# Prologue order, checks in seven pieces, three gather slots and earlier finishes in a graph layer

## The edit

- The load that gives the first entry of each tile of dst takes whole rows of 128 entries. The loads of dst and src rows go behind x on SyncE's queue. GpSimd gathers the near tiles before it casts those rows, and the starts are found one chunk earlier. The turned keys are copied by VectorE, the lanes by ScalarE.
- The checks stand in seven pieces at ticks 4 to 13 in place of two at 17 and 18, and the flag at 17 in place of 20.
- Gathered rows have three slots in place of two; the first gathered batch is summed at tick 10 in place of 15, the last at 380 in place of 379.
- A finish waits only for batches and superblocks that can reach its nodes, by a lower and now an upper bound of each batch; the upper bound is checked too. Finishes after the 384 pairs have buffers of their own for x and alternate between two banks.

```diff
-    XR = 3
+    XR, GR = 2, 3
-        ITEM_AT[14 * (g + 1) + 1] = ("g", COUNT_BATCHES + g)
+        ITEM_AT[10 if g == 0 else 6 + (PAIRS - 10) * g // (GATHERS - 1)] = ("g", COUNT_BATCHES + g)
     def needed(q):
-        n1 = min(QUADS[q][1] * P, nodes)
-        last = max(i for i in range(FULL + 1) if LOW_STEP * i - LOW_BACK < n1)
-        n = [ITEM_ADD[NUMBER[(kind, i)]] for kind, i in ITEMS if i <= last]
-        return max(n + [SUM_ADD[s] for s in range(NSB) if s * SBN < n1])
+        n0, n1 = QUADS[q][0] * P, min(QUADS[q][1] * P, nodes)
+        n = [ITEM_ADD[NUMBER[(kind, i)]] for kind, i in ITEMS
+             if LOW_STEP * i - LOW_BACK < n1 and HIGH_STEP * i + LOW_BACK + W2 > n0]
+        return max(n + [SUM_ADD[s] for s in range(NSB) if s * SBN < n1 and (s + 1) * SBN > n0])
...
+    FIRST_LATE = len([t for t in FINAL_AT if t <= PAIRS])
+    XL = NQ - FIRST_LATE
...
-        gathered = sb("gathered", [P, 2, JK, 2, P], F16)
+        gathered = sb("gathered", [P, GR, JK, 2, P], F16)
...
+        x_late = counts_all[:, NSB % 2, 0:2 * XL * 4 * P].bitcast(F32).rearrange("p (q t f) -> p q t f", q=XL, t=4)
...
+        def final_bank(n):
+            return cnt[0] if FIRST_LATE <= n < NQ and n % 2 else made
...
-            sp.dma_start(firsts_i[:, 0:FTC - 1], at(dst, 0, [[P, P], [P * P, FTC - 1]]),
-                         allow_slow_non_contiguous=True).then_inc(s_first, 16)
+            sp.dma_start(first_tiles[:, 0:FTC - 1, :], at(dst, 0, [[P, P], [P * P, FTC - 1], [1, P]])).then_inc(s_first, 16)
...
                 sp.dma_start(hx[:, c0:c1, :], node_tiles(x, c0, c1)).then_inc(s_x[c], 16)
...
+            sp.dma_start(rows_i[0:FULL, :], dst[0:FULL * BATCH].rearrange("(n e) -> n e", e=BATCH)).then_inc(s_dst, 16)
+            sp.dma_start(srcs_i[0:GATHERS, :],
...
+            pool.wait_ge(s_tilei, 1)
+            tiles_of_dst = dst[0:FT * P].rearrange("(n e) -> n e", e=P)
+            for c in range(GCH):
+                gather(near[:, c, :], tiles_of_dst, at_tile_i[:, c:c + 1], s_near[c])
+
             pool.wait_ge(s_dst, 16)
             pool.tensor_copy(rows[0:FULL, :], rows_i[0:FULL, :]).then_inc(s_rowsf, 1)
...
             for g in range(GATHERS):
-                if g >= 2:
-                    pool.wait_ge(s_i1, NUMBER[("g", GATH_ORDER[g - 2])] + 1)
+                if g >= GR:
+                    pool.wait_ge(s_i1, NUMBER[("g", GATH_ORDER[g - GR])] + 1)
...
             for c in range(CHUNKS):
+                normalize(c)
                 if c + 1 < CHUNKS:
                     deviation(c + 1)
-                normalize(c)
-                if c == 3:
+                high_part(c)
+                if c == 5:
                     copy_rel()
...
             find_tiles()
-            for c in range(CHUNKS + 2):
...
+            statistics(0)
+            index_tiles()
+            scales(0)
+            statistics(1)
+            nc.vector.tensor_copy(iota_key[:, :, :], iota[:, 0:KEYW].unsqueeze(2).broadcast_to([P, KEYW, 2]))
+            for c in range(1, CHUNKS):
+                if c + 1 < CHUNKS:
+                    statistics(c + 1)
+                scales(c)
+                low_part(c - 1)
+                if c == 3:
+                    find_starts()
+                if c == 4:
                     rel_of_rows()
...
+                if t == 4:
+                    check_spans()
+                if t == 6:
+                    check_spans_least()
+                if t == 8:
+                    check_windows()
+                if t == 9:
+                    check_tail()
+                if 11 <= t <= 13:
+                    check_keys(t - 11)
                 if t == 17:
-                    check_rows()
-                if t == 18:
-                    check_keys()
-                if t == 20:
                     raise_flag()
```

More of the change, by code:

```diff
@@ L79, in build @@
     AGG = max(NWIDE * WIDE, nodes + W2, TILES * P)
-    LOW_STEP, LOW_BACK = 90, 48
+    LOW_STEP, HIGH_STEP, LOW_BACK = 90, 91, 48
     QUADS = [(q, min(q + 4, TILES)) for q in range(0, TILES, 4)]
@@ L142, in build, with ring_turn @@
     FINALS = [FINAL_AT[t] for t in sorted(FINAL_AT)]
+    FIRST_LATE = len([t for t in FINAL_AT if t <= PAIRS])
+    XL = NQ - FIRST_LATE
+    def ring_turn(n):
+        return n if n < FIRST_LATE else n - XL
     TICKS = max(max(FINAL_AT) + 2, max(ITEM_AT) + 3)
@@ L175, in build @@
         zero = sb("zero", [P, 1])
-        lower_i = sb("lower_i", [P, 1], I32)
-        lower = sb("lower", [P, 1])
+        bound_i = sb("bound_i", [P, 2], I32)
+        bound = sb("bound", [P, 2])
         shift_in = sb("shift_in", [P, FULL])
@@ L202, in build @@
         tail_lof = sb("tail_lof", [P, 1])
-        below = sb("below", [P, 1])
+        below = sb("below", [P, 2])
         tail_rel = sb("tail_rel", [P, KK])
-        firsts_i = sb("firsts_i", [P, FTC], I32)
         firsts = sb("firsts", [P, FTC])
@@ L250, in build @@
         later = early[:, 0:FTC * GPAD].rearrange("p (c g) -> p c g", c=FTC)
+        first_tiles = gathered[:, 2, :, :, :].rearrange("p k a f -> p (k a f)")[:, 0:2 * FTC * P].bitcast(I32).rearrange(
+            "p (c e) -> p c e", c=FTC)
         group5_i = gathered[:, 0, :, :, :].rearrange("p k a f -> p (k a f)")[:, 0:2 * GPAD].bitcast(I32)
         group5 = gathered[:, 1, :, :, :].rearrange("p k a f -> p (k a f)")[:, 0:2 * GPAD].bitcast(F32)
+        x_late = counts_all[:, NSB % 2, 0:2 * XL * 4 * P].bitcast(F32).rearrange("p (q t f) -> p q t f", q=XL, t=4)
         gen_rows = edge_rows[:, 1, :, :, :].rearrange("p j k f -> p (j k) f")[:, 0:K, :]
@@ L293, in build @@
         s_keyT = sem("keys_turned")
+        s_laneT = sem("lanes_turned")
         s_keyc = sem("keys_copied")
@@ L321, in build @@
         s_place = sem("place_onehots_ready")
-        s_gath = [sem(f"gathered{s}") for s in range(2)]
+        s_gath = [sem(f"gathered{s}") for s in range(GR)]
         s_i1 = sem("items_summed")
@@ L347, in build, with x_for @@
         s_out = [sem(f"out_stored{s}") for s in range(XR)]
+        s_xl = [sem(f"x_late{s}") for s in range(XL)]
+        s_outl = sem("late_out_stored")
+        def x_for(n):
+            if FIRST_LATE <= n < NQ:
+                return x_late[:, n - FIRST_LATE, :, :], s_xl[n - FIRST_LATE], 16
+            r = ring_turn(n)
+            return x_ring[:, r % XR, :, :], s_xa[r % XR], 16 * (r // XR + 1)
+        def final_bank(n):
+            return cnt[0] if FIRST_LATE <= n < NQ and n % 2 else made
         def node_tiles(a, t0, t1):
@@ L395, in load_x, with stored @@
             def load_x(n):
-                slot, (q0, q1) = n % XR, QUADS[FINALS[n % NQ]]
-                if n >= XR:
-                    sp.wait_ge(s_out[slot], 16 * (n // XR))
+                (q0, q1), (to, done, _) = QUADS[FINALS[n % NQ]], x_for(n)
+                if FIRST_LATE <= n < NQ:
+                    sp.wait_ge(s_sum, NSB - 1)
+                elif ring_turn(n) >= XR:
+                    sp.wait_ge(s_out[ring_turn(n) % XR], 16 * (ring_turn(n) // XR))
                 if q1 < TILES:
-                    sp.dma_start(x_ring[:, slot, :, :], node_tiles(x, q0, q1)).then_inc(s_xa[slot], 16)
+                    sp.dma_start(to, node_tiles(x, q0, q1)).then_inc(done, 16)
                 else:
-                    sp.dma_start(x_ring[0:LAST, slot, 0, :], x[(TILES - 1) * P:nodes, :]).then_inc(s_xa[slot], 16)
+                    sp.dma_start(to[0:LAST, 0, :], x[(TILES - 1) * P:nodes, :]).then_inc(done, 16)
             def store(n):
-                slot, (q0, q1) = n % XR, QUADS[FINALS[n % NQ]]
+                (q0, q1), (of, _, _) = QUADS[FINALS[n % NQ]], x_for(n)
+                done = s_outl if FIRST_LATE <= n < NQ else s_out[ring_turn(n) % XR]
                 sp.wait_ge(s_fo, n + 1)
                 if q1 < TILES:
-                    sp.dma_start(node_tiles(out, q0, q1), x_ring[:, slot, :, :]).then_inc(s_out[slot], 16)
+                    sp.dma_start(node_tiles(out, q0, q1), of).then_inc(done, 16)
                 else:
-                    sp.dma_start(out[(TILES - 1) * P:nodes, :], x_ring[0:LAST, slot, 0, :]).then_inc(s_out[slot], 16)
-            def stored(last):
+                    sp.dma_start(out[(TILES - 1) * P:nodes, :], of[0:LAST, 0, :]).then_inc(done, 16)
+            def stored(turns):
                 for slot in range(XR):
-                    sp.wait_ge(s_out[slot], 16 * len(range(slot, last, XR)))
+                    sp.wait_ge(s_out[slot], 16 * len(range(slot, turns, XR)))
+                sp.wait_ge(s_outl, 16 * XL)
             for j in range(2):
@@ L425, in _ @@
                          h16[0:LAST, TILES - 1, :, :].rearrange("p a f -> p (a f)")).then_inc(s_store, 16)
-            for n in range(XR - 1):
-                load_x(n)
+            load_x(0)
             e, f = 0, 0
@@ L435, in _ @@
                 if t in FINAL_AT:
+                    if f + 1 < FIRST_LATE:
+                        load_x(f + 1)
                     store(f)
-                    if f + XR - 1 < NQ:
```

(109 more changed lines are left out.)

17 lines of the change are left out of this document (7 added, 10 removed).

## What the kernel has to compute

```python
# x [6250,128], dst sorted, src and dst [106250], edge_attr [106250,128]
h = relu(layernorm(x))
agg_src  = segment_sum(h[src], dst, 6250)
agg_edge = segment_sum(edge_attr, dst, 6250)
out = x + relu(concat([h, agg_src, agg_edge]) @ W.T + b)
```

## Baseline

| | us |
|---|---|
| median of 3 runs (lowest to highest) | 565.19 (564.73 to 568.21) |
| the profiled execution | 564.15 |
| its span | 562.0 |
| busy: TensorE / GpSimd / VectorE / ScalarE | 426.1 / 370.0 / 350.8 / 295.6 |
| granted TensorE clock, share of full | 0.952 |

### Profiler output for the unedited kernel

How to read it: one execution, slowest core, us unless ns; L and a number is a source line. 1 busy time by engine, 2 the same in 40 slices (tenths; PEclk the granted TensorE clock), 3 DMA queues, 4 the chain that set the end, 5 groups by cost and what they waited for, 6 DMA issues and landing times.

```text
span 562.0 us, 13774 instructions
## 1 busy us (share of the span) xinstructions
PE 426.1 (76%) x5277; PEld 347.9 (62%) x5277; DVE 350.8 (62%) x926; ACT 295.6 (53%) x574; POOL 370.0 (66%) x360
## 2 busy tenths in 40 slices
PE   0130188469999988869698979797799869989963
PEld 0120176248788776758587858685677658867853
DVE  2994356687778775647577648476657636866033
ACT  5577544346666555536465646465556535655100
POOL 3327574437878777777777777777777777777300
PEclk9999989869999999989899989899989979999998
DMA  5935333346676675557567656575656646751033
GB/s 142 289 104 157 87 109 91 85 139 180 195 217 192 188 237 178 165 148 215 160 180 219 186 162 216 168 199 161 215 165 195 164 156 183 235 173 50 13 94 102
DMA packets 75198, 91.53 MB, mean 163 GB/s; under 512 B 8858, under 2 KB 69533, under 8 KB 75134
## 3 DMA queue, kind: packets, MB, share of 16 engines
q1 hardware_dynamic: 62997, 67.21, 39.8%
q0 software_dynamic: 11392, 22.58, 14.4%
q10 hardware_dynamic: 744, 0.85, 0.6%
HBM read 84.21 MB, written 6.40 MB: 161 GB/s over the span
## 4 chain that ended last, share of the span: by engine, by line
POOL 53%; issue 16%; PE 13%; DVE 8%; DMA 5%; ACT 4%; DVEq 1%; POOLq 0%; SPq 0%
POOL gathered L482 51%; PE bank L1054 3%; PE bank L992 2%; DMA firsts_i<-in_dst 2%; POOL counts L482 2%; DMA gathered<-h_dram,idx 2%; PE bank L1083 1%; PE bank L1069 1%; PE bank L1016 1%; PE bank L1070 1%; ACT hx L551 1%; DMA counts<-in_src,start_i 1%; ACT agg L541 1%; PE bank L984 1%; DVE stats L679 1%
## 5 line engine op out<-in xcount | busy, mean ns | idle before, releaser
L482 POOL DMA_INDIRECT gathered<-h_dram,idx x324 | 340.4, 1050 | 122.9 <-issue 102.3
L613 ACT CAST counts<-bank 128x490 f16<-128x490 f32 x384 | 218.5, 573 | 75.6 <-PE bank L1083 66.1
L1054 PE MATMUL bank<-counts,h 128*128 128x240 f16 x1568 | 217.2, 269 | 0.7 <-ACT counts L613 0.7
L1054 PEld LDWEIGHTS bank<-counts,h 128*128 128x128 f16 x1568 | 154.2, 98 | 17.1 <-ACT counts L613 0.9
L1083 PE MATMUL bank<-hot 128*128 128x245 f16 x768 | 151.8, 280 | 10.0 <-ACT counts L613 4.7
L839 DVE TENSOR_TENSOR hot<-key,iota_key 128x980 f16<-128x980 f16 x192 | 127.8, 666 | 41.0 <-PE bank L1083 35.5
L827 DVE TENSOR_TENSOR agg<-agg,bank 128x128 f32 x98 | 28.1, 286 | 110.2 <-PE bank L1044 95.0
L1083 PEld LDWEIGHTS bank<-hot 128*128 128x128 f16 x768 | 66.6, 100 | 39.9 <-issue 23.6
L602 ACT COPY part<-bank 128x128 f32<-128x128 f32 x98 | 26.1, 266 | 120.0 <-PE bank L1016 64.6
L839 DVE TENSOR_TENSOR hot<-lane,iota_lane 128x512 f16<-128x512 f16 x192 | 80.8, 421 | 0.0
L1016 PE MATMUL bank<-edge_rows,onehot 128*32 128x128 f32 x1662 | 63.4, 286 | 0.7 <-issue 0.7
(11 more groups left out here) (132 smaller groups left out, 268.6 us busy)
## 6 DMA issues: line engine op xcount, KB each, us to landing
edge_rows<-in_edge_attr SPq DMA_DIRECT2D x69, 768.0 KB
gathered<-h_dram,idx POOLq DMA_INDIRECT x324
x_ring<-in_x SPq DMA_DIRECT2D x12, 256.0 KB, 3.3
result<-x_ring SPq DMA_DIRECT2D x12, 256.0 KB, 2.3
hx<-in_x SPq DMA_DIRECT2D x6, 448.0 KB, 6.8
h_dram<-h SPq DMA_DIRECT2D x6, 448.0 KB
counts<-in_dst ACTq DMA_DIRECT2D x1, 414.0 KB
hx<-in_x SPq DMA_DIRECT2D x1, 384.0 KB
```

Source lines behind the costliest of these rows:

```text
L482: pool.indirect_dma_start(out=dest, out_offset=None, in_=table, in_offset=bass.IndirectOffsetOnAxis(ap=index, axis=0)).then_inc(done, 16)
L613: nc.scalar.copy(counts[s % 2][:, :, 2 * GN * n:2 * GN * (n + 1)], cnt[t % 2][:, 0:2 * KEYW].rearrange("p (n a) -> p a n", a=TILES)).then_ ...
L1054: last = nc.tensor.matmul(sums[s % 2][:, 0:SBN], h16[:, n // 2, n % 2, :], counts[s % 2][:, n // 2, :], start=(n == 0), stop=(n == SUMS - 1))
```

## Forecast, written ahead of the run

GpSimd's 327 issues were taken to bound the loop: a start at 52 us plus 447 us put the last issue at about 499 us, about 21 us more gave a span near 520, and 3 us to median gave 523 us (512 to 538).

## On the chip

| | before | after |
|---|---|---|
| median, us (executions) | 564.96 (4) | 526.69 (4) |
| the profiled execution, us | 564.15 | 524.91 |
| its span, us | 562.0 | 523.0 |
| busy: TensorE / GpSimd / VectorE / ScalarE, us | 426.1 / 370.0 / 350.8 / 295.6 | 421.6 / 369.9 / 352.3 / 293.8 |

What follows compares the result with a forecast made beforehand.

Steps and rivals of the forecast that it cites:

- GpSimd bounds the loop and the stream keeps its length: Loop: GpSimd's indirect DMAs are the whole chain, and the change leaves the same 327 issues, about 447 us.
- The four finishes that moved into the loop: Finishes of nodes 4096 to 6143 no longer need the last superblocks; with shorter waits they cost TensorE about 8 us.
- The three waits for a slot: GpSimd's pauses, 20.3 us together: nearly none expected with three slots, a first sum at tick 10 and checks in pieces.
- The stretch behind the last issue: After GpSimd's last issue: three finishes remain, one of a single tile, so the end comes about 21 us later, not 37.
- both terms: Prologue: first entries land some 5 us sooner as whole rows; with the remaining prologue, windows and stored h are ready 8.5 us earlier.
- The rest of the prologue: First entries to first gather: 3.5 us shorter, with casts and checks of rows out of the way of starts and normalization.

## Afterwards

### Why the prediction was right, and where it was not

The main cause: the kernel is bound by GpSimd's stream of 327 indirect DMAs, which took 444 us before and after, and the change took away what stood around that stream. Its pauses fell from 20.3 us to none, the stretch behind its last issue from 37.2 to 22.3 us, and its start moved from 60.6 to 56.6 us. These make the 39.0 us by which the span fell, from 562.0 to 523.0 us; the median fell from 565.0 to 526.7 us, where 523 us was predicted.

- **GpSimd bounds the loop and the stream keeps its length: right.** 447 us were expected for it, 444.1 measured. The four finishes that moved into the loop were priced at some 8 us of TensorE, to come out of its waits. TensorE waited 27.5 us for gathered rows, where it had waited 36.5 us before, and 34.6 us in a run in which the four finishes stayed behind the loop. So the moved work cost nothing on the chain that these traces show.
- **The three waits for a slot go: right in size, 20.3 us.** The prediction credited the third slot, the earlier first sum and the checks in pieces together. The runs show that they cover for each other. With two slots and all else changed there was no wait and the ratio to the kernel before was 0.9314. With three slots, but the old ticks and the old checks, there was none either, and the ratio was 0.9301. With two slots, old ticks and old checks, 15.3 us of waits came back and the ratio was 0.9557, against 0.9329 of the changed kernel. The remaining 5 us go with the new prologue, by the timelines alone: the first counts now follow the first gather by 4.2 us and not by 10.0. All three runs had that prologue.
- **The stretch behind the last issue shrinks from 37 to about 21 us: right, measured 22.3.** The prediction gave it all to the finishes that move into the loop. With the upper bound taken away and seven finishes again behind the counts, the stretch was 31.3 us, not 37.2, because a late finish then takes 1.79 us in alternating banks with x already loaded, where it had taken 3.6 us. So 9.0 us are the bound's by these executions (about 7 us by the medians), and 5.9 us belong to the banks and buffers, which the prediction did not price.
- **The start, where both terms missed.** It was said that whole rows would let the first entries of dst land some 5 us sooner. The size was near and the cause wrong: VectorE read them at 6.9 us in place of 12.8, but with single entries in the new order it read them at 4.4 us, and with the loads of the batches' dst and src rows back at the head of the other queue at 13.5 us (whole rows) and 12.4 us (single entries). Those two row loads, of 414 and 162 KB, had held them; whole rows cost 2.5 us. That the size came out near is luck. The Trainium skill, DMA: Bandwidth & Descriptors, section "Issuing engines are not separate DMA queues", says that DMAs started by different engines run on the same 16 DMA engines and interleave. The trace agrees, as a load issued at 0.9 us on SyncE's queue came 6.6 us (whole rows) or 8.1 us (single entries) later for what stood on ScalarE's queue. The Trainium skill, DMA: Bandwidth & Descriptors, section "Rules for kernel authors", says that a last dimension that is not contiguous becomes one descriptor per element, and advises to rearrange it. Here the contiguous form was bought with 128 times the bytes (415 KB in place of 3), and the single entries came first, at 4.4 us against 6.9.
- **The rest of the prologue was to be 3.5 us shorter and was 2.0 us longer.** The first gather was predicted 8.5 us earlier and came 4.0 us earlier: from the first entries to it the kernel took 47.7 us before and 49.7 us after. The prediction wanted the casts of the dst and src rows out of the way of the starts and of the normalization. Before, they were not in the way: GpSimd ran them from 9.95 to 12.81 us, while VectorE was waiting for the first entries. In the changed kernel their rows land later, and they run from 28.05 to 30.97 us, in the middle of VectorE's chain, where a comparison of the near tiles took 3.7 us in place of 1.3, as the last section shows. The row step, 2.5 us on VectorE, stood in the chain before and after; with it moved behind the last chunk the first gather started at 53.8 us. Without that step and without the 2.4 us of the comparison it would start at about 51.4 us, an estimate from these two figures. With the row loads back in front (one execution with each form of the first entries), the first gather was at 61.3 to 61.7 us, 0.8 to 1.1 us later than in the kernel before, so the moved row loads are the whole gain of the start.

The prediction landed within 4 us because the large terms (pauses and the stretch behind) were read from rows of the stretches themselves, and in part by luck: the start was 4.6 us later than predicted and the stream 2.9 us shorter, which left the last issue at 500.7 us, where 499 was predicted. What stays open: why the stream's length varies by 8 us between kernels with the same issues (the executions of the changed kernel alone have spans from 523.0 to 528.8 us), which hides changes of two or three microseconds; and how the earlier first sum and the checks in pieces share the effect that they have together.

### What to carry to other kernels

Where one engine's queue is the chain, count its issues, leave them, and look at three places: when the first one may start, where it pauses for a buffer, and what still stands behind the last. A deeper ring and an earlier first consumer (here together with checks that no longer hold TensorE in one piece) can do the same job, so price them as one and not as a sum. Work behind the last issue that depends only on early data costs its full time there, and almost nothing inside the loop as long as TensorE has waits to fill; what must stay behind gains from two banks. Before moving work out of an engine's way, look in the trace whether it is in the way, and what stands where it will go.

### What the runs showed of the hardware that was not expected

- Single entries of four bytes, 830 of them, were there sooner (4.4 us) than whole rows of 512 bytes (6.9 us), and either came at 12 to 13 us when 576 KB stood at the head of another engine's queue.
- VectorE's comparisons stretched beside GpSimd's casts. In the changed kernel six comparisons of 128x128 ran over two casts on GpSimd, on the timeline:

```profile
27.76 3.68 DVE L740 TENSOR_SCALAR counts<-counts,first_node 128x128 f32<-128x128 int32 x6
28.05 1.51 POOL L518 CAST counts<-counts 69x1536 f32<-69x1536 int32 x1 [5.85 <-DMA counts<-in_dst]
...
29.52 1.45 POOL L520 CAST counts<-counts 27x1536 f32<-27x1536 int32 x1
```

  The view of that line has 275/282/1490 ns as least, median and longest. In the kernel before, the same casts had ended when the first entries were read at 12.81 us, and the comparisons stood alone:

```profile
9.95 1.46 POOL L477 CAST counts<-counts 69x1536 f32<-69x1536 int32 x1 [6.82 <-DMA counts<-in_dst]
11.36 1.45 POOL L479 CAST counts<-counts 27x1536 f32<-27x1536 int32 x1
...
36.00 1.26 DVE L709 TENSOR_SCALAR counts<-counts,first_node 128x128 f32<-128x128 int32 x6
```

  In the run with the row loads in front and whole rows, the casts had also ended before the comparisons (1.26 us), but they met other steps of VectorE:

```profile
28.82 1.47 POOL L515 CAST counts<-counts 69x1536 f32<-69x1536 int32 x1
...
29.11 1.21 DVE L721 SCALAR_TENSOR_TENSOR shift<-mv,rstd 128x7 f32<-128x7 f32 x1
30.23 2.41 POOL L517 CAST counts<-counts 27x1536 f32<-27x1536 int32 x1
30.24 1.08 DVE L727 SCALAR_TENSOR_TENSOR h<-hx,h 128x896 f16<-128x896 f32 x1
```

  The comparisons took 3.68 to 3.74 us in the seven kernels in which they met the casts and 1.26 us in the three in which they did not, so the meeting cost 2.4 us of the normalization chain. Either engine can be the one that is held: in these lines a step of VectorE that takes 0.17 us elsewhere took 1.21 beside the first cast, and the second cast took 2.41 us in place of 1.45 beside another step of VectorE. The Trainium skill, SBUF — State Buffer, section "Who interferes with whom", says that a VectorE instruction in a two-port mode and GpSimd lock each other out of a shared pair of ports for a whole instruction, and names `tensor_scalar` and casts among those that can enter such a mode when their operands allow it. The trace agrees in shape: single steps of 0.28 us became up to 1.49 us, about the length of a cast (1.45 to 1.51 us). No run here shows the ports themselves.
